# Two hardware loops written out as a plain list of steps, and 79 sorted blocks in place of 80

**Profiler page.** The page is one execution under the profiler, slowest core; times in us unless marked ns, Lnnn a source line. Parts: engine busy times, 40 slices in busy tenths (PEclk is TensorE's granted clock), DMA queues, the critical chain, the costliest instruction groups (busy, mean ns, idle before and its releaser), DMA issues.

```text
span 1877.7 us, 32636 instructions
## 1 busy us (share of the span) xinstructions
PE 1791.1 (95%) x10023; PEld 1412.8 (75%) x10024; DVE 1267.9 (68%) x3640; ACT 778.2 (41%) x1579; POOL 467.0 (25%) x742
## 2 busy tenths in 40 slices
PE   8999999989979997769999999999999999999997
PEld 6566666577757775548888888888888888888886
DVE  5787777465423333677797787878878778877843
ACT  2776777632223333433334333433433433443221
POOL 2455555516844444010001001100100110110000
PEclk9999999999999998879999999999999999999999
DMA  9910000002333332510220221122022112202210
GB/s 355 228 28 1 0 0 1 1 12 96 119 96 106 106 108 88 218 59 27 91 86 23 74 90 54 37 90 85 6 90 85 55 41 91 85 6 74 74 46 12
DMA packets 92161, 138.18 MB, mean 74 GB/s; under 512 B 18564, under 2 KB 76164, under 8 KB 91524
## 3 DMA queue, kind: packets, MB, share of 16 engines
q1 hardware_dynamic: 85124, 117.83, 19.6%
q0 software_dynamic: 6912, 18.92, 2.9%
HBM read 98.51 MB, written 38.22 MB: 73 GB/s over the span
## 4 chain that ended last, share of the span: by engine, by line
PE 40%; issue 39%; DVE 9%; POOL 8%; ACT 2%; DMA 1%; DVEq 0%; POOLq 0%; ACTq 0%; SPq 0%
PE bank L620 5%; PE bank L194 5%; PE bank L641 4%; PE bank L1344 4%; POOL sorted_in L868 3%; PE bank L203 2%; PE bank L1302 2%; PE bank L1407 2%; PE bank L1350 2%; PE bank L1332 2%; PE bank L1435 1%; PE bank L631 1%; PE bank L549 1%; PE bank L1414 1%; POOL down_w L2238 1%
## 5 line engine op out<-in xcount | busy, mean ns | idle before, releaser
L194 PE MATMUL bank<-moe_xT,up_w 128*128 128x256 f32 x2304 | 546.0, 380 | 0.0
L194 PEld LDWEIGHTS bank<-moe_xT,up_w 128*128 128x128 f32 x2304 | 438.8, 191 | 59.9
L237 ACT ACTIVATE moe_silu<-bank 128x256 f32<-128x256 f32 x288 | 110.6, 384 | 567.0 <-PE bank L194 565.0
L203 PE MATMUL bank<-down_w,moe_hT 128*128 128x256 f32 x1152 | 302.5, 385 | 3.5 <-ACT moe_y L240 2.1
L203 PEld LDWEIGHTS bank<-down_w,moe_hT 128*128 128x128 f32 x1152 | 207.2, 190 | 35.3 <-issue 6.6
L1598 DVE TENSOR_REDUCE tops<-bank 128x4 f32<-128x1024 f32 (+1 forms) x96 | 117.5, 1224 | 56.1 <-PE bank L1344 54.0
L1497 ACT ACTIVATE probs<-bank 128x1024 f32<-128x1024 f32 x96 | 98.7, 1028 | 80.3 <-PE bank L1350 80.3
L336 POOL TENSOR_TENSOR moe_prstd<-moe_pmv,minus_half 128x2 f32<-128x2 f32 x16 | 12.4, 776 | 456.8 <-DVE moe_pmv L314 456.8
L304 DVE TENSOR_TENSOR moe_hT<-moe_silu,bank 128x256 f32<-128x256 f32 x256 | 107.7, 421 | 8.8
L303 DVE TENSOR_TENSOR moe_silu<-moe_silu,up_w 128x256 f32<-128x256 f32 x192 | 81.1, 422 | 44.1 <-ACT moe_silu L237 38.6
L620 PE MATMUL bank<-up_w,moe_xT 128*128 x320 | 109.5, 465 | 0.9 <-ACT moe_xT L686 0.6
(11 more groups left out here) (314 smaller groups left out, 3303.6 us busy)
## 6 DMA issues: line engine op xcount, KB each, us to landing
up_w<-comb_rows SPq DMA_DIRECT2D x32, 768.0 KB, 5.5
m<-decay_rows SPq DMA_DIRECT2D x16, 1024.0 KB, 5.0
comb_got<-results SPq DMA_DIRECT2D x16, 768.0 KB, 7.7
moe_rows<-sorted_in SPq DMA_DIRECT2D x80, 128.5 KB, 2.1
sorted_in<-zero SPq DMA_DIRECT2D x10, 1024.0 KB, 9.7
down_w<-comb_rows SPq DMA_DIRECT2D x16, 512.0 KB, 8.3
up_w<-in_up SPq DMA_DIRECT2D x2, 3168.0 KB, 15.5
up_w<-in_up SPq DMA_DIRECT2D x2, 2304.0 KB, 12.5
```

The costliest lines, as they stand in the source:

```text
L194: last = mm(k.bank[:, UP_BANK + i % 3, half * S:(half + 1) * S], m.w_up[:, c, at + half * m.inter:at + (half + 1) * m.inter], m.xT[:, par, ...
L203: last = mm(k.bank[:, SUM_BANK, j * D:(j + 1) * D], m.hT[:, i % 3, j * P:(j + 1) * P], m.w_down[:, m.expert(i), :], start=(i == 0 and j == ...
L237: nc.scalar.activation(m.silu[:, i % 3, :], k.bank[:, UP_BANK + i % 3, 0:S], ACT.Silu).then_inc(m.silu_ready, 1)
```

**Timings so far.**

| What | Value |
|---|---|
| TensorE (PE) busy | 1791.1 us, 95% of the span |
| VectorE (DVE), ScalarE (ACT), GpSimd (POOL) busy | 68%, 41%, 25% |
| Instructions in the span | 32636 |
| Instruction queues (q8, q14) | 49 packets, 0.80 MB; 76 packets, 0.62 MB |
| PE in the block stretch, 533 to 733 us | busy 198.74 us of 200.00 |
| PE waits for DVE's copy of the router's logits (L1394 for L1646) | 1.9 us in 4 times, longest 0.6 |
| PE waits for ACT's moe_y (L203 for L240), behind the loop, at 1769.71 us | 1.04 us |

**Reference program.**

```python
# x: (16, 256, 256): 16 sequences of 256 tokens
x = x + layernorm(attention(layernorm(x)))   # 16 heads, 4 key/value heads, rope, causal softmax
x = x + layernorm(moe0(layernorm(x)))        # 16 experts, top 2, inter 176, and a shared expert
x = x + layernorm(ssm(layernorm(x)))         # projection, conv of 4 taps, selective scan, gate, norm
x = x + layernorm(moe1(layernorm(x)))        # 16 experts, top 8, inter 128, and shared experts

# moe0: only the two best experts of a token count
weights, indices = top_k(softmax(t @ gate_w.T), 2)
y = sum(swiglu(t, w1[e], w3[e], w2[e]) * where(indices == e, weights, 0).sum(-1) for e in range(16))
```

**Change tried.**

`go_through`, which put the middle periods of a layer into a hardware loop, goes; all engines now take `go_all`, which writes every period out with constant numbers. The list of blocks becomes a plain one of 79 blocks. The rows that are filled in DRAM, and the buffers' sizes there, stay at 80 blocks.

```diff
-def go_through(layer, eng, step, chain=None, links=0):
-    for s in layer.head():
-        step(*s)
-    before = chain.count if chain else 0
-    with eng.Fori(0, layer.turns) as it:
-        if chain:
-            chain.turns = it * links
-        for s in layer.pair(it):
-            step(*s)
-    if chain:
-        assert chain.count - before == links, chain.count - before
-        chain.turns, chain.count = 0, before + layer.turns * links
-    for s in layer.rest():
-        step(*s)
 def link(self, ins):
     ins.then_inc(self.sem, 1)
     self.count += 1
-    self.eng.wait_ge(self.sem, self.count + self.turns)
+    self.eng.wait_ge(self.sem, self.count)
-SLOTS = 80
+SLOTS = 79
+FILLED = 80
+def block_steps():
+    for b in (0, 1):
+        yield "fetch", b
+    yield "turn_x", 0
+    yield "up", 0
+    for b in range(SLOTS):
+        if b + 1 < SLOTS:
+            yield "turn_x", b + 1
+        if b + 2 < SLOTS:
+            yield "fetch", b + 2
+        if b > 0:
+            yield "down", b - 1
+        yield "turn", b
+        if b + 1 < SLOTS:
+            yield "up", b + 1
+    yield "down", SLOTS - 1
 # in attention_tensor, and likewise in the other engines of attention and of the tail
-    go_through(m, pe, step)
+    go_all(m, step)
 # in attention_vector
-    go_through(m, dve, step, chain, 2 * (2 + 2 * 1 + 1 + 2 + 2))
+    go_all(m, step)
 # in sparse_tensor, and likewise in the other engines
-    go_all(m.blocks, block)
+    for what, b in block_steps():
+        block(what, b)
-            expert = expert_of(b, 1)
...
+def load_expert(b):
+    experts[b] = pe.value_load(m.table[0:1, b:b + 1], min_val=0, max_val=E - 1)
```

**Forecast.** The prediction took TensorE to bound the kernel in all three places changed. Its terms, 2.5 + 2.2 + 5.4 = 10 us, taken from 1885 us gave 1875 us, with a range of 1866 to 1885 us.

**Effect.** Faster: a run takes 0.75% less time than it did.

The kernel after takes 1870.0 us (median of 7 runs, 1867.09 to 1875.2) where the kernel before takes 1884.29 us in the same comparison (median of 7, 1882.3 to 1890.9). The ratio is 0.9925, with a 95% interval from 0.9906 to 0.9945, that is 10.4 to 17.7 us less. The profiled execution after took 1870.0 us. Stretches are therefore compared between the same two instructions, and the time by the ratio.

The account below looks back on a forecast made before the run.

Parts of the forecast that it names:

- The place and the bound: All three changed places: TensorE bounds them, so plain steps give back only what TensorE loses in the loops.
- One block less, 2.5 us: Block stretch: dropping one of 80 blocks saves one block's pitch, 2.5 us.
- Attention, 2.2 us, by the branch on VectorE: Attention's loop: without VectorE's branch, its copy of the router's logits no longer comes late; about 2.2 us back.
- The tail, 5.4 us: Fused loop: of 0.7 us a period that a plain list might not pay, 0.45 us taken for 12 periods, 5.4 us.
- No new stalls: Added program: read once and straight on, so no new stalls of size expected.
- The rival: 20 periods leaving the loops: longer program late, 1.04 us lost each, 21 us, ending at 1896 us; slower by over 0.5%: 0.07.

**Why the prediction was right about the time, and where its steps missed.**

The main cause of the gain is VectorE's register work in the hardware loops. In a loop the sequence's number is a register, and VectorE computes the counts of its waits and the addresses of its columns ahead of the steps that need them. TensorE, which bounds the tail, waits for VectorE in every period; over the 12 middle periods its two main waits for VectorE's results fell from 11.6 to 5.5 us. With VectorE's steps alone written out, the 12 middle periods of the tail took 788.41 us where they took 794.04 us in loops and 787.39 us with all engines written out; with all engines but VectorE written out they took 793.31 us. The time of that last kernel fell by 3.4 to 7.7 us all the same, of which the two stretches show 1.9 us; where the rest lies was not found. With only the registers put back on VectorE, in a list without jumps, a period took 66.10 us, against 65.61 us with constants in the same run. The trace of the kernel before shows these instructions at the line of the chained waits. The columns are line, engine's queue, operation and count, then the shortest, median and longest time in ns:

```profile
L40 DVEq ALU_OP  x710: 40/40/40, 124.0 to 1692.9; - x178
...
L40 DVEq FUSED_REGOPS  x10: 53/53/53, 122.7 to 1566.5; - x10
```

710 times 40 ns are 28 us of VectorE's queue at this line alone, most of it hidden behind other work; the tail lost 6.65 us for all reasons together.

- **The place and the bound.** The prediction said that TensorE bounds all three places, and that only what it loses in the loops can come back. That held: VectorE's busy time hardly moved (1267.9 to 1262.0 us of the span), and the gain came through TensorE's waits.
- **One block less, 2.5 us.** The pitch held at 2.52 us a block. The stretch of the blocks fell by 3.07 us, of which 0.33 us comes from the list's other form, which loads the first experts ahead of the blocks. Four executions with 80 blocks took 202.17 to 205.15 us there, three with 79 blocks 199.10 to 199.38 us, and 1.0 us was lost again between the last block and the tail, so the term cannot be sized more closely. Alone, with the loops kept, the 79 blocks gave a ratio of 0.9995 (0.9982 to 1.0007); in that program's profiled execution the tail's loop took 2.2 us longer, which takes back most of the term.
- **Attention, 2.2 us, by the branch on VectorE.** The mechanism was right, the size was low: the 8 periods gave back 2.94 us, of which VectorE alone 2.53 us. The kernel before shows VectorE idle just behind its branch, before the step ahead of the logits' copy:

```profile
165.04 1.22 DVE L1598 TENSOR_REDUCE tops<-bank 128x8 f32<-128x1024 f32 x1 [0.53 <-issue]
166.18 0.18 DVE L1646 COPY logits<-bank 128x32 f32 x1
```

  The list of waits has this gap once a turn, 1.7 us in all: 0.17 us where the loop begins, and 0.53, 0.50 and 0.48 us behind the three branches back. It is gone when VectorE is written out; with registers put back in a list without jumps it appears once, at the load of the register. Register work came on top: 0.04 to 0.08 us a period, by the run with registers put back.
- **The tail, 5.4 us.** This is the term that was mis-sized most, by 1.25 us. The prediction measured 0.7 us a period between a loop period and the one behind the loop, and took away 0.25 us for the norm and combine that VectorE no longer has there. A plain period with all its work takes 65.61 us, so the missing norm and combine are worth only 65.61 - 65.02 - 0.44 = 0.15 us, and the loop cost 0.55 us a period, 6.65 us for 12. The prediction also left open who makes TensorE late in the tail; the runs name VectorE's registers.
- **No new stalls.** The prediction expected none of size from the longer program, and that held: TensorE is busy 131.23 of 131.23 us in two plain tail periods. The rival was that each of the 20 periods that leave the loops would lose a wait like the 1.04 us that TensorE spends once behind the tail's loop; that wait appears in none of them.
- **The sum.** 10 us were forecast. The three terms give 2.5 + 2.94 + 6.65 = 12.1 us, and the medians of the timed runs 14.3 us; their interval, from 10.4 to 17.7 us, holds both of these, and the forecast lies just below it. The time, 1870.0 us, lies in the range of 1866 to 1885 us, 5 us below the likeliest 1875. Two of the three terms were too small, attention's by 0.7 us and the tail's by 1.25 us, and no error cancelled another. Where the other 2 us of the timed gain stand was not found; the interval is wider than that.

On jumps, the Trainium skill, "Runtime: NRT & Kernel Launch", section "Instruction fetch mechanics", says that a taken branch to code outside the pages held on chip waits for a fetch. The pause in attention is not such a wait: VectorE stands still for about 0.5 us behind each of its three branches back, while the trace of the kernel before has no packet of either instruction queue between 162 and 300 us. That loops fetch code again, the trace does show: the packets of one instruction queue (q14) fall from 76 to 56 when only VectorE's loops go, though its program grows. In the tail both periods of a turn are equally long in the kernel before (66.17 and 66.17 us), so there the jump did not reach TensorE.

**What to carry to other kernels.**

In this kernel a hardware loop cost VectorE register instructions ahead of its waits and addresses in each pass, and not only a pause at the branch. Where a kernel is built like this one, write out first the engine that the bounding engine waits for, and compare the same instruction's spacing in a period with registers and in one with constants that does the same work, for the price. Here the written-out VectorE alone brought 8.16 of 9.59 us in the two loop stretches. A wait that the profile puts down to issue can hide a wait for another engine: 6.1 us of issue became 5.2 us of waiting for VectorE when TensorE alone was written out.

**What the runs showed that was not expected.**

- The idle time of TensorE understated the loop's cost. In the 12 tail periods it was busy 791.25 of 794.04 us, 2.8 us idle, but the same work then took 787.39 us, 6.65 us less. Its modelled ends cover the rest, and the spacing of one instruction does not.
- The same source of the tail's loop took 794.04 us in one program and 796.22 us in another that differs only in the blocks ahead of it. VectorE lost 0.35 us at one step in the first period of each of 6 turns, and each time a packet of the instruction queue q14 started 0.7 us behind that step. A late fetch of the loop's code would look like this, but no run tried it, and the cause stays open.
- VectorE's pause of 0.48 to 0.53 us behind a branch in attention came without any packet of an instruction queue, so it cannot be put down to fetching.
- The plain program fetched more for one queue and less for the other: q8 went from 49 packets to 84, q14 from 76 to 65, and the time that these packets took stayed at 0.3% and 0.1% of the engines' span or less.
